# A transformer layer in software-pipelined slots: another table of slots for the side jobs

**Profile.** How to read it: one execution, slowest core, us unless ns; L and a number is a source line. 1 busy time by engine, 2 the same in 40 slices (tenths; PEclk the granted TensorE clock), 3 DMA queues, 4 the chain that set the end, 5 groups by cost and what they waited for, 6 DMA issues and landing times.

```text
span 930.4 us, 17767 instructions
## 1 busy us (share of the span) xinstructions
PE 838.8 (90%) x5972; PEld 305.4 (33%) x5972; DVE 830.8 (89%) x1551; ACT 717.1 (77%) x1379; POOL 639.9 (69%) x1230
## 2 busy tenths in 40 slices
PE   5459888999999998999989998999989999999977
PEld 2212322233333332333333332333333432333245
DVE  5897899998999999999999999999999999999254
ACT  2126898878978798789978798789978898878913
POOL 1298785788767886688767886688767886446622
PEclk8656999999999999999999999999999999999998
DMA  6400022011120122002220122002220121000010
GB/s 207 158 24 2 36 92 73 10 36 56 49 70 2 59 92 66 17 12 88 64 70 2 58 92 65 18 9 91 64 69 2 59 92 41 20 24 2 2 46 23
DMA packets 43500, 47.89 MB, mean 51 GB/s; under 512 B 5990, under 2 KB 35986, under 8 KB 43410
## 3 DMA queue, kind: packets, MB, share of 16 engines
q1 hardware_dynamic: 43410, 46.76, 15.8%
HBM read 29.45 MB, written 17.30 MB: 50 GB/s over the span
## 4 chain that ended last, share of the span: by engine, by line
PE 52%; DVE 25%; ACT 13%; issue 4%; POOL 3%; DMA 1%; SPq 1%; DVEq 0%; POOLq 0%; ACTq 0%
DVE row_max L844 15%; PE o_bank L550 13%; PE bank L536 9%; ACT probs L705 8%; PE bank L608 8%; PE bank L568 5%; PE bank L526 4%; PE bank L556 4%; PE bank L617 4%; PE bank L575 3%; DVE stats L863 2%; DVE x1n L910 2%; ACT x_res L769 2%; PE bank L595 1%; DVE o_scaled L858 1%
## 5 line engine op out<-in xcount | busy, mean ns | idle before, releaser
L844 DVE TENSOR_REDUCE row_max<-bank 128x1 f32<-128x512 f32 x1024 | 642.4, 680 | 44.6 <-PE bank L536 43.2
L705 ACT ACTIVATE probs<-bank 128x512 f32<-128x512 f32 x1024 | 560.0, 603 | 88.8 <-PE bank L526 78.3
L526 PE MATMUL bank<-q_stack,k_stack 32*128 32x512 f16 x1024 | 253.1, 392 | 27.3 <-DVE row_max L844 13.4
L550 PE MATMUL o_bank<-probs,v_sb 128*17 128x512 f32 x2016 | 269.0, 606 | 0.0
L536 PE MATMUL bank<-k_stack,q_stack 32*128 32x512 f16 x1024 | 215.5, 400 | 26.8 <-DVE row_max L844 22.6
L536 PEld LDWEIGHTS bank<-k_stack,q_stack 32*128 32x128 f16 x1024 | 51.2, 91 | 280.4 <-ACT probs L705 122.5
L1210 POOL TENSOR_TENSOR o_rms<-o_ms,minus_half 128x8 f32<-128x8 f32 x62 | 103.2, 1664 | 4.9
L608 PE MATMUL bank<-x2T,t 128*114 128x512 f16 x384 | 101.9, 393 | 3.7 <-DVE x2T L896 1.1
L526 PEld LDWEIGHTS bank<-q_stack,k_stack 32*128 32x128 f16 x1024 | 63.5, 91 | 87.3 <-DVE row_max L844 39.2
L1225 POOL TENSOR_TENSOR gT<-x1n,gT 114x512 f16<-114x512 f32 x48 | 55.6, 1159 | 30.9 <-ACT gT L774 30.9
L1193 POOL TENSOR_TENSOR o_diff<-o_scaled 128x128 f32<-128x128 f32 x62 | 28.4, 459 | 45.4 <-DVE o_scaled L858 45.3
(11 more groups left out here) (154 smaller groups left out, 994.3 us busy)
## 6 DMA issues: line engine op xcount, KB each, us to landing
q_stack<-stack_q SPq DMA_DIRECT2D x64, 128.0 KB, 2.2
k_stack<-stack_k SPq DMA_DIRECT2D x64, 128.0 KB, 2.3
x_pre<-in_x SPq DMA_DIRECT2D x8, 512.0 KB, 3.9
stack_q<-parts SPq DMA_DIRECT2D x8, 512.0 KB, 2.8
stack_k<-parts SPq DMA_DIRECT2D x8, 512.0 KB, 3.2
x_res<-in_x SPq DMA_DIRECT2D x8, 512.0 KB, 3.9
out<-x SPq DMA_DIRECT2D x7, 512.0 KB, 3.0
stack_q<-parts SPq DMA_DIRECT2D x8, 256.0 KB, 3.4
```

Of the source, the lines that this page charges most:

```text
L526: pe.matmul(bank[:, :], k_stack[rows, q, chunk * P:chunk * P + P], q_stack[rows, q, :], start=True, stop=True).then_inc(st_ready, 1)
L550: mm = pe.matmul(sums[32 * slot:32 * slot + VD + 1, :], v_sb[:, b % 2, c, head, :], probs[:, q % 2, c, slot, :], start=(c == 0), stop=(c = ...
L705: act.activation(probs[:, q % 2, chunk, 2 * pair + j, :], job_bank("ST", 16 * q + n, b)[:, :], ACT.Exp, scale=exp_unit).then_inc(exp_done, 1)
L844: dve.tensor_reduce(row_max[:, q % 2, m // 2, max_slot(m, j):max_slot(m, j) + 1], job_bank("S", 16 * q + 2 * m + j, b)[:, :], AX.X, ALU.ma ...
```

**Timings so far.**

- median of 3 runs: 931.66 us (929.03 to 934.72)
- profiled execution: time, span: 932.22 us, 930.4 us
- PE (TensorE matmul) busy: 838.8 us, 90%
- DVE (VectorE) busy: 830.8 us, 89%
- ACT (ScalarE) busy: 717.1 us, 77%
- POOL (GpSimd) busy: 639.9 us, 69%
- chain that ended last: PE 52%, DVE 25%, ACT 13%, issue 4%, POOL 3%

**Computes.**

```python
# x: 8 x 512 x 256; 16 heads of 2 x 8, values of 16; feed-forward width 682
def _L0_attn_ref(x, Wq, Wk, Wv, Wo, ...):
    q = (x @ Wq.T).reshape(b, t, 2 * H, HD)
    k = (x @ Wk.T).reshape(b, t, 2 * H, HD)
    v = (x @ Wv.T).reshape(b, t, H, 2 * HD)
    ... # rotary embedding of q and k, split in q1, q2 and k1, k2
    p1 = jax.nn.softmax(s1, axis=-1)
    o1 = jnp.einsum('bhts,bshd->bthd', p1, v)
    p2 = jax.nn.softmax(s2, axis=-1)
    o2 = jnp.einsum('bhts,bshd->bthd', p2, v)
    attn = o1 - lam * o2
    attn = attn * rms * gamma * (1.0 - LAMBDA_INIT)
    return attn.reshape(b, t, H * 2 * HD) @ Wo.T

def _L0_ffn_ref(x, w1, w3, w2):   # weights are made ternary first
    g = jax.nn.silu(x @ w1q.T) * (x @ w3q.T)
    return g @ w2q.T

x = x + _L0_attn_ref(_layernorm(x), ...)
x = x + _L0_ffn_ref(_layernorm(x), ...)
```

**Change tried.** The table `PLAN` gets other numbers. The entries are the slots of a job's parts, in order. What differs: the down jobs on TensorE move from slots 3, 5, 7, 27 to 1, 5, 7, 25, their ends on VectorE from 5, 7, 9, 29 to 3, 7, 11, 27; both transposes after the second layer norm stand in slot 30; the first value job moves from 29 to 26; the last A block moves from 59 to 55; the first layer norm's second transpose goes from 8 to 9 and the low half of its result from 10 to 11; the split of the maxima is in other slots, its seventh entry at 51 where it was at 54. Some copies, statistics and rotary steps move by one to four slots. No instruction is added or removed; the banks follow from the new table.

```diff
 PLAN = {
-    "OT": tuple(8 * k + 1 for k in range(QUADS)), "MT": tuple(8 * k + 2 for k in range(QUADS)),
-    "out": tuple(8 * k + 2 for k in range(QUADS)), "max_rows": tuple(8 * k + 3 for k in range(QUADS)),
-    "copy_o": tuple(8 * k + 7 for k in range(QUADS)),
-    "X1T": (6, 8), "xh_high": (7, 9), "xh_low": (8, 10),
-    "QK": (11, 13, 15, 19), "raw": (12, 14, 16, 20), "cast": (21, 21, 35, 35),
-    "V": (29, 31), "v": (30, 32),
-    "AT": (17, 18), "attn_high": (18, 19), "attn_low": (19, 20),
-    "OP": (21, 23), "residual": (23, 25),
-    "X2T": (30, 32), "x2_high": (31, 33), "x2_low": (32, 34),
-    "A": (35, 39, 45, 49, 53, 59), "tanh": (36, 40, 46, 50, 54, 60), "gate_a": (37, 41, 47, 51, 55, 61),
-    "B": (37, 43, 47, 51, 55, 61), "gate_b": (38, 44, 48, 52, 56, 62), "g_high": (38, 44, 48, 52, 56, 62),
+    "OT": (1, 9, 17, 25, 33, 41, 49, 56),
+    "MT": (2, 9, 18, 27, 34, 42, 50, 59),
+    "out": (2, 10, 18, 26, 35, 42, 50, 58),
+    "max_rows": (3, 12, 19, 28, 35, 43, 51, 59),
+    "copy_o": (7, 15, 23, 32, 39, 47, 55, 63),
+    "X1T": (5, 9),
+    "xh_high": (6, 10),
+    "xh_low": (7, 11),
+    "QK": (11, 13, 15, 19),
+    "raw": (12, 14, 16, 20),
+    "cast": (21, 22, 35, 36),
+    "V": (26, 31),
+    "v": (27, 34),
+    "AT": (17, 18),
+    "attn_high": (19, 19),
+    "attn_low": (19, 20),
+    "OP": (21, 23),
+    "residual": (23, 25),
+    "X2T": (30, 30),
+    "x2_high": (31, 31),
+    "x2_low": (32, 32),
+    "A": (35, 39, 45, 49, 53, 55),
+    "tanh": (36, 40, 46, 50, 54, 56),
+    "gate_a": (37, 41, 47, 51, 55, 57),
+    "B": (37, 43, 47, 51, 55, 61),
+    "gate_b": (38, 44, 48, 52, 56, 62),
+    "g_high": (38, 44, 48, 53, 57, 62),
     "g_low": (39, 45, 49, 53, 57, 63),
-    "DN": (3, 5, 7, 27), "finish": (5, 7, 9, 29),
-    "stats1": (0, 0, 1, 1), "mean1": (2,), "norm1": (3,),
-    "stats2": (24, 24, 26, 26), "mean2": (27,), "norm2": (27,),
-    "split": tuple(8 * k + 6 for k in range(QUADS)),
+    "DN": (1, 5, 7, 25),
+    "finish": (3, 7, 11, 27),
+    "stats1": (0, 0, 1, 1),
+    "mean1": (1,),
+    "norm1": (3,),
+    "stats2": (25, 25, 26, 26),
+    "mean2": (27,),
+    "norm2": (27,),
+    "split": (5, 13, 22, 29, 38, 47, 51, 60),
     "normalise": (3, 11, 19, 32, 38, 43, 51, 59),
-    "rope": (14,) * 6 + (22,) * 4 + (31,) * 4 + (37,) * 2,
+    "rope": (16, 16, 16, 16, 16, 16, 26, 26, 26, 26, 32, 32, 32, 32, 37, 37),
     "down_weights": (4, 7, 11),
 }
```

**Estimate beforehand.** With no work added or removed, only each stage's limit, TensorE or VectorE, was to count. Gains of 1.4 and 1.0 us minus 1.2 us gave 1.2 us in 6 iterations, 7 us in all: 924.5 us, range 914 to 936.

**Effect.** Run time went down by 0.56%.

| | before | after |
|---|---|---|
| median | 931.18 us (928.21 to 934.72, 6 runs) | 925.9 us (925.05 to 927.64, 6 runs) |
| ratio | | 0.9944, 95% interval 0.9918 to 0.9971 |
| span of the profiled execution | 930.4 us | 925.8 us |

A forecast was written before the change was run, and what follows sets the result against it.

The forecast's parts named there:

- That each stage has another limit and jobs should go to slots where TensorE is not it: Down jobs to slots 1 and 25, value job to 26, where VectorE leads: 4.3 us an iteration if fully hidden.
- That the first down job, moved from slot 3 to 1, saves 1.4 us an iteration: Slot 3 to 1, from TensorE's stage to VectorE's at the iteration boundary: the job's whole 1.42 us hidden, 1.4 us gained.
- That the low half of the first layer norm's result, a slot later, costs 0.7 us: First query job awaits this half, on VectorE 0.68 us behind two more row maxima: 0.7 us of new wait.
- That the last A block, in slot 55 beside the fifth B block, costs 0.5 us: Slot 55: the last A block next to B's fifth crowds TensorE, costing 0.5 us an iteration.
- That the transposes' copies in one slot are only a risk: With the wait before the queries, 2.5 us lost an iteration while the moved down job saves only 0.5 us: 945 us.
- That all is multiplied by six iterations: Net gain of 1.2 us in each of the 6 iterations said to have all jobs, 7 us in all.

**Why the prediction was right in its time and wrong in its sum.**

The change took the median from 931.18 to 925.9 us (ratio 0.9944, 0.9918 to 0.9971); 924.5 us had been forecast. The main cause is the middle of the iteration, slots 24 to 36: the last down job at 25, the first value job at 26, both transposes after the second layer norm in 30, and ScalarE's copies of them and of the value tile and the casts spread over other slots. Put alone on the kernel before, these took it from 929.64 to 923.55 us, ratio 0.992 (0.9894 to 0.9947), the whole gain in the median and rather more, and 0.93 of the 1.09 us that a steady iteration gains.

*That each stage has another limit and jobs should go to slots where TensorE is not it.* Right as an idea, and it held in the middle: the down and value jobs moved to 25 and 26 shorten slots 24 to 36 by 0.58 us in each steady iteration. Forecast were 1.0 us, and moved alone these jobs left the whole iteration only 0.13 us shorter; the 0.58 us stay only together with the transposes' part.

*That the first down job, moved from slot 3 to 1, saves 1.4 us an iteration.* This is the step that failed. Moved alone it made the kernel slower, 933.78 us (ratio 1.0044, 1.0027 to 1.0062): in four of the five full iterations of its trace the clock fell to 1.2 GHz behind a wait of 1.29 us for a bank in slot 0, and the job ran up to 2.37 us while ScalarE starved for 2.45 us. In the one full iteration in which the clock stayed up behind the same wait the move saved 0.3 us (104.39 us against 104.68), not 1.4; a fall cost 1.3 us more. TensorE's idle time at the boundary (11.78 of 14 us busy) was taken for free room; it was there because the next score tiles waited for row maxima (1.87 us for the first), and the row of 0.89 of the clock beside it was read over. In the full change the job runs at full clock, and the first twelve slots gain only 0.17 us. But with the job taken out of slot 1 of the changed kernel (934.82 us) every steady iteration of the traced execution was 2.3 us longer, and the clock fell there for 6.8 us each time. So neither slot has a worth of its own: what it costs depends on whether the clock holds, and that on the whole table. What tips it wasn't isolated.

*That the low half of the first layer norm's result, a slot later, costs 0.7 us.* Mis-sized: the first query job does wait for that result now, but for 0.19 us, and it starts 18.82 us after slot 0 where it started after 18.94. TensorE enters slot 9 about 0.5 us earlier than before, relative to slot 0, and slot 11 0.13 us later, but the transpose that moved from 8 to 9 keeps it busy for 0.66 us and accounts for that. This is read from traces; this move wasn't undone alone.

*That the last A block, in slot 55 beside the fifth B block, costs 0.5 us.* Mis-sized: with that block put back in 59 an iteration is 0.1 us shorter. With the whole change slots 52 to 56 got 1.4 us longer, but 56 to 60 got 1.0 us shorter and 60 to 64 another 0.2: the time lost is made up.

*That the transposes' copies in one slot are only a risk.* Wrong: this part was left out of the sum, and it makes half of what slots 24 to 36 gain. Before, the chain that ended last ran in slots 33 to 37 through ScalarE, with two casts ahead of the first tanh (start, us, what):

```profile
535.33 1.08 ACT probs L705 x2
536.41 1.02 ACT parts L755 x2
537.44 0.59 ACT x_res L769
538.03 0.98 ACT probs L705 x2
...
539.05 1.07 PE bank L608 x4
```

In the changed kernel one cast stands there and the other a slot later:

```profile
530.39 1.08 ACT probs L726 x2
531.48 0.51 ACT parts L776
531.98 0.59 ACT x_res L790
532.57 0.98 ACT probs L726 x2
...
533.60 1.07 PE bank L629 x4
```

TensorE's first B block (the last of these rows) comes 3.2 us after the first of them, where it took 3.7. With the transposes, casts and second value copy moved alone the kernel took 927.38 us (ratio 0.9964, 0.9947 to 0.998) and slots 24 to 36 were 0.53 us shorter; which of those moves counts most was not parted. The 0.5 us of the cast has just that size, but that it is the cast is not shown.

*That all is multiplied by six iterations.* Only five have all jobs. Five times 1.09 us measured is 5.5 us; the 7 us forecast were six times 1.2 us. Outside those five iterations the traced executions differ mainly by the clock: a fall of 6.8 us in iteration 1 (counted from 0) of the kernel before went away (that iteration won 3.4 us, its own share of the change included), and a new one came in iteration 7 (3.4 us lost, 2.7 of them by the fall). The start and iteration 0 lost 1.4 us and the end won 0.6. That the two falls cancel is luck, and so is it that a first term far too large, two costs too large, a missing term and a wrong count made a good total. The traced execution of the kernel with the middle parts alone has neither fall, which with its steady gain of 0.93 us explains why it is as fast as it is. Each trace is of one execution; how much of a median is the clock's in the others isn't shown.

On the clock, the Trainium skill, page "TensorE: Matmul & The Clock Gate", section "A second HAM failure mode: psum-queue depth-cycling", says that short idle gaps between groups of matmuls, from cycling through PSUM banks, can make TensorE's clock go back and forth between its two levels. The traces agree that it can fall behind such short gaps: with the first down job moved alone it fell after a wait of 1.29 us for a bank, and with that job put back in slot 3 of the changed kernel after waits of 0.30 and 0.95 us. They also show the same gaps without a fall: 1.29 us in the kernel with the middle parts alone, 1.87 us at three of the five boundaries between iterations 1 and 6 of the kernel before. What decides it stays open.

**What to carry to other kernels.**

Date the slots by an instruction that occurs a fixed number of times in each, and compare two schedules slot by slot: busy shares and the chain name the limit of a stage, only this shows where a shorter stage is given back. Idle TensorE time next to a lowered clock is no free room: ask what the engine waits for there (here banks dealt by the same table) before a job is put in it. When several jobs move together, run the parts alone and in pairs, and compare whole iterations too; here one part of the change held nearly all of the gain, and its two halves, each alone, kept over the whole iteration only 0.19 of 0.53 us and 0.13 of 0.58 us.

**What the hardware showed unexpectedly.**

The clock fell without any long pause of TensorE. In the changed kernel with the first down job back in slot 3 it was busy 2.15 of 3.4 us, with no wait of a matmul over 0.95 us, and ran at 0.50 for the next 6.8 us, in each of five iterations of the traced execution; the kernel with the middle parts alone, busy for 2.12 of 3.4 us, kept 1.00.

What a fall costs depends on what it meets. One of 6.8 us in iteration 7 of the changed kernel, where TensorE is needed, cost 2.7 us: that iteration took 98.75 us, and 96.04 us without a fall in the same kernel with the first down job back in slot 3. One of 3.4 us at the boundary of the kernel before, where VectorE is the limit (579 to 585 us), cost hardly anything: the iteration that began with it took 104.80 us, the two before it, without one, 104.68 and 104.69. With the down job moved into that boundary a fall of the same length cost 1.3 us (105.70 us against 104.39 in the same execution).

Falls differ between executions of one kernel, and its time with them: of eleven executions of the kernel before, the one with the lowest mean granted clock, 0.952, took 933.52 us and the one with the highest, 0.963, took 926.61 us.
